# Overflow code of a mixture-of-experts layer: from sixteen branches per pair of experts to a counted loop

## The edit

The flags become two numbers for each pair: how many tiles overflow, and a word with one bit for each of them. TensorE and ScalarE load the count and run a loop (`Fori`) that many times over one copy of the body. VectorE loads the bit word once and tests the 16 bits one after the other; for a set bit it first copies the tile's 128 x 1024 bf16 activations and its gates to fixed places (`OX`, `OG3`), from which TensorE's single body reads. Semaphore values start from zero in each round: VectorE clears four of them when both others have said that they are done (`oE`), and releases them through `oP` and `oA`. A pair that overflows nowhere is skipped with no `Else` part. The weights of the pair after next are requested one unit later and no longer wait for the spill's semaphore.

```diff
-        mx_all = TMP[0:1, 0:NU + NPE]
-        ...
-        V.do(lambda v: v.reduce_max(mx_all[:, NU:NU + NPE], mx, axis=AX.X))
-        flag_tok.append(V.tick(lambda v: v.tensor_scalar(FLG[:, :], mx_all, SLOTS + 0.5, None,
-                                                         ALU.is_gt)))
+        V.do(lambda v: v.tensor_scalar(over, mx, SLOTS + 0.5, None, ALU.is_gt))
+        V.do(lambda v: v.reduce_sum(EX[0:1, 0:NPE], row(over), axis=AX.X))
+        V.do(lambda v: v.tensor_tensor(row(bits), row(over), <2**t>, ALU.mult))
+        V.do(lambda v: v.reduce_sum(EX[0:1, NPE:2 * NPE], row(bits), axis=AX.X))
+        flag_tok.append(V.tick(lambda v: v.tensor_copy(FLG[:, :], EX[0:1, 0:2 * NPE])))
...
         def tensor(e):
-            with any_of(e):
+            n = many(e)
+            with e.If_ne(n, 0):
                 for sem, v in banks_free + weights:
                     e.wait_ge(sem, v)
-                for t in range(NT):
-                    nT, nV, nS = bT + 3 * t, bV + 4 * t, bS + 2 * t
-                    with this_of(e, t):
-                        e.wait_ge(oV, nV + 1)
-                        for mm in turn_mms(p, t, OPUT) + gather_mms(t, OPUT):
-                            ins = mm(e)
-                        ...
-                        e.wait_ge(oV, nV + 4)
-                    with e.Else():
-                        e.sem_inc(oT, 3)
-            with e.Else():
-                e.sem_inc(oT, kT)
+                with e.Fori(0, n):
+                    e.wait_ge(oV, 1)
+                    for mm in turn_mms(OG3, OPUT) + gather_mms(OX, OPUT):
+                        ins = mm(e)
+                    ...
+                    e.wait_ge(oV, 4)
+                    e.sem_inc(oE, 1)
+                    e.wait_ge(oP, 1)
+                    e.sem_clear(oP)
 
         def vector(e):
-            with any_of(e):
+            n = many(e)
+            with e.If_ne(n, 0):
                 e.drain()
+                ...
+                e.reg_load(tile_reg[0], FLG[0:1, NPE + p:NPE + p + 1])
                 for t in range(NT):
-                    nT, nV, nS = bT + 3 * t, bV + 4 * t, bS + 2 * t
-                    with this_of(e, t):
-                        put_op(e, OPUT, p, t, SLOTS).then_inc(oV, 1)
-                        ...
-                        e.drain()
-                    with e.Else():
-                        e.sem_inc(oV, 4)
-            with e.Else():
-                e.sem_inc(oV, kV)
+                    e.reg_alu(tile_reg[1], tile_reg[0], 1 << t, ALU.bitwise_and)
+                    with e.If_ne(tile_reg[1], 0):
+                        one_tile(e, t)
+
+        def one_tile(e, t):
+            e.tensor_copy(OX, x1b(t))
+            e.tensor_copy(OG3, G3[:, (t * NE + 2 * p) * 3:(t * NE + 2 * p + 2) * 3])
+            put_op(e, OPUT, RK[:, t * NE + 2 * p: t * NE + 2 * p + 2], SLOTS).then_inc(oV, 1)
+            e.wait_ge(oS, 1)
+            e.reduce_sum(OGS[:, :], PS[:, MB * 512 + 128: MB * 512 + 131],
+                         axis=AX.X).then_inc(oV, 1)
+            ...
+            e.wait_ge(oT, 3)
+            for jh in range(2):
+                a = acc(t, jh * 512, (jh + 1) * 512)
+                ins = e.tensor_tensor(a, bank(OB2[jh]), a, ALU.add)
+            ins.then_inc(oV, 1)
+            e.wait_ge(oE, 2)
+            for sem in (oT, oV, oS, oE):
+                e.sem_clear(sem)
+            e.sem_inc(oP, 1)
+            e.sem_inc(oA, 1)
 
         def scalar(e):
-            with any_of(e):
+            n = many(e)
+            with e.If_ne(n, 0):
                 e.wait_ge(*back)
-                for t in range(NT):
-                    with this_of(e, t):
-                        ...
-                    with e.Else():
-                        e.sem_inc(oS, 2)
-            with e.Else():
-                e.sem_inc(oS, kS)
+                with e.Fori(0, n):
+                    ...
+                    e.wait_ge(oV, 4)
+                    e.sem_inc(oE, 1)
+                    e.wait_ge(oA, 1)
+                    e.sem_clear(oA)
...
-            if 2 * p + 5 < NE:
+        for q in range(NPE - 2):
+            if u == at_end[q] + 1:
                 for i in range(2):
-                    load_e(2 * p + 4 + i, [e_end[u], o_end[p]])
+                    load_e(2 * q + 4 + i, [e_end[u]])
```

More of the change, by code:

```diff
@@ L73, in build @@
     d_cb = nc.dram_tensor("cb", [128, 384], dt.bfloat16, kind="ExternalInput").ap()
-    d_ci = nc.dram_tensor("ci", [128, 128], dt.float32, kind="ExternalInput").ap()
+    d_ci = nc.dram_tensor("ci", [128, 144], dt.float32, kind="ExternalInput").ap()
     d_y = nc.dram_tensor("y", [TOK, D], dt.float32, kind="ExternalOutput").ap()
@@ L89, in build @@
     CB = alloc("s_CB", [128, 384], dt.bfloat16)
-    CI = alloc("s_CI", [128, 128], dt.float32)
+    CI = alloc("s_CI", [128, 144], dt.float32)
     idb, before, ones = CB[:, 0:128], CB[:, 128:256], CB[:, 256:384]
@@ L110, in build @@
     OGS = alloc("s_OGS", [128, 1], dt.float32)
-    FLG = alloc("s_FLG", [1, NU + NPE], dt.int32)
+    FLG = alloc("s_FLG", [1, 2 * NPE], dt.int32)
     EP2 = alloc("s_EP2", [128, NT], dt.float32)
@@ L613, in build, with put_op @@
     OXS, OPUT, OPT = WP[:, 3072:4096], WP[:, 4480:4608], PR[:, 4608:4736]
-    def put_op(v, dst, p, t, first):
+    OX, OG3 = WP[:, 4608:5632], WP[:, 5632:5638]
+    def put_op(v, dst, rank, first):
         return v.tensor_tensor(
@@ L619, in put_op, with turn_mms @@
             CI[:, first:first + SLOTS].unsqueeze(1).to_broadcast([128, 2, SLOTS]),
-            RK[:, t * NE + 2 * p: t * NE + 2 * p + 2].unsqueeze(2).to_broadcast([128, 2, SLOTS]),
+            rank.unsqueeze(2).to_broadcast([128, 2, SLOTS]),
             ALU.is_equal)
-    def turn_mms(p, t, m):
+    def turn_mms(gates, m):
         o = MB * 512
@@ L628, in turn_mms @@
             c = slice(i * 64, (i + 1) * 64)
-            g = (t * NE + 2 * p + i) * 3
             mms.append(lambda t_, c=c, i=i: t_.matmul(
@@ L633, in turn_mms, with gather_mms @@
             c = slice(i * 64, (i + 1) * 64)
-            g = (t * NE + 2 * p + i) * 3
-            mms.append(lambda t_, c=c, i=i, g=g: t_.matmul(
-                PS[c, o + 128:o + 131], m[:, c], G3[:, g:g + 3], start=True, stop=True,
+            mms.append(lambda t_, c=c, i=i: t_.matmul(
+                PS[c, o + 128:o + 131], m[:, c], gates[:, i * 3:(i + 1) * 3], start=True, stop=True,
                 tile_position=(0, i * 64)))
         return mms
-    def gather_mms(t, m):
+    def gather_mms(x, m):
         mms = []
@@ L646, in mm @@
                     return t_.matmul(PS[i * 64:(i + 1) * 64, o:o + 128],
-                                     x1b(t)[:, dc * 128 + i * 64: dc * 128 + (i + 1) * 64], m,
+                                     x[:, dc * 128 + i * 64: dc * 128 + (i + 1) * 64], m,
                                      start=True, stop=True, tile_position=(0, i * 64))
@@ L690, in place @@
         V.wait(xs_tok.get(u - 3))
-        p_tok[u] = V.tick(lambda v: put_op(v, put(u), p, t, 0))
+        p_tok[u] = V.tick(lambda v: put_op(
+            v, put(u), RK[:, t * NE + 2 * p: t * NE + 2 * p + 2], 0))
     def gather(u):
@@ L697, in gather @@
         claim(MB)
-        done = all_mms(turn_mms(p, t, put(u)))
+        done = all_mms(turn_mms(G3[:, (t * NE + 2 * p) * 3:(t * NE + 2 * p + 2) * 3], put(u)))
         S.wait(done)
@@ L708, in gather @@
         claim(GB + 1)
-        done = all_mms(gather_mms(t, put(u)))
+        done = all_mms(gather_mms(x1b(t), put(u)))
         S.wait(done)
@@ L758, in flags, with row @@
         cnt = CNT[:, :].rearrange("o (t p i) -> o p t i", t=NT, i=2)
-        mx_all = TMP[0:1, 0:NU + NPE]
-        mx = mx_all[:, 0:NU].rearrange("o (p t) -> o p t", t=NT)
-        V.do(lambda v: v.tensor_reduce(mx, cnt, axis=AX.X, op=ALU.max))
+        def row(ap):
+            return ap.rearrange("o (p t) -> o p t", t=NT)
+        mx, over, bits = TMP[0:1, 0:NU], OB[0:1, 0:NU], OB[0:1, NU:2 * NU]
+        V.do(lambda v: v.tensor_reduce(row(mx), cnt, axis=AX.X, op=ALU.max))
         vdrain()
-        V.do(lambda v: v.reduce_max(mx_all[:, NU:NU + NPE], mx, axis=AX.X))
+        V.do(lambda v: v.tensor_scalar(over, mx, SLOTS + 0.5, None, ALU.is_gt))
         vdrain()
-        flag_tok.append(V.tick(lambda v: v.tensor_scalar(FLG[:, :], mx_all, SLOTS + 0.5, None,
-                                                         ALU.is_gt)))
-    oT, oV, oS = mksem("oT"), mksem("oV"), mksem("oS")
-    o_end = {}
-    flag_reg = {}
+        V.do(lambda v: v.reduce_sum(EX[0:1, 0:NPE], row(over), axis=AX.X))
+        V.do(lambda v: v.tensor_tensor(
+            row(bits), row(over), CI[0:1, 128:128 + NT].unsqueeze(1).to_broadcast([1, NPE, NT]),
+            ALU.mult))
+        vdrain()
+        V.do(lambda v: v.reduce_sum(EX[0:1, NPE:2 * NPE], row(bits), axis=AX.X))
+        vdrain()
+        flag_tok.append(V.tick(lambda v: v.tensor_copy(FLG[:, :], EX[0:1, 0:2 * NPE])))
```

(92 more changed lines are left out.)

## The program it belongs to

```python
top_p, top_i = jax.lax.top_k(probs, TOP_K)          # TOP_K = 6 of 16 experts
...
gate = jnp.zeros((T, E)).at[jnp.arange(T)[:, None], flat_i].add(flat_p)
acc = jnp.maximum(jnp.sum(gate, axis=-1), EPS)
out = jnp.zeros_like(x)
for e in range(E):
    out = out + x @ expert_w[e] * gate[:, e:e + 1]  # expert_w[e] is 1024 x 1024
out = out / acc[:, None]
```

## The kernel as it stood

| what | us |
|---|---|
| median of 3 runs | 1799.45 (1798.5 to 1801.14) |
| the profiled execution, its own time | 1800.59 |
| its span, core 0 (the slowest) | 1799.0 |
| spans of cores 1 to 7 | 1792.1, 1774.9, 1757.5, 1794.2, 1730.7, 1754.5, 1791.6 |
| PE busy on core 0 | 1590.5 (88%) |
| DVE / ACT busy on core 0 | 727.2 (40%) / 1307.3 (73%) |
| instruction queue q8 | 3.52 MB, 0.8% of the DMA engines' span |

### Profiler output for the unedited kernel

How to read it: one execution, slowest core, us unless ns; L and a number is a source line. 1 busy time by engine, 2 the same in 40 slices (tenths; PEclk the granted TensorE clock), 3 DMA queues, 4 the chain that set the end, 5 groups by cost and what they waited for, 6 DMA issues and landing times.

```text
span 1799.0 us, 55343 instructions; the slowest of 8 cores (1730.7 to 1799.0 us)
## 1 busy us (share of the span) xinstructions
PE 1590.5 (88%) x23176; PEld 1002.2 (56%) x23176; DVE 727.2 (40%) x1715; ACT 1307.3 (73%) x1626; POOL 72.8 (4%) x55
## 2 busy tenths in 40 slices
PE   5999999999999999999877789999479999929896
PEld 3666555565555655656545545567346566616563
DVE  2132222222222222222167776556336565506487
ACT  2799999999999999999998755545235454415453
POOL 1000000000000000000000000000000000000056
PEclk9999999999999999999988899999789999959898
DMA  9910010100100101000310220263040404013013
GB/s 149 259 27 2 3 20 2 19 3 2 20 2 2 20 3 19 2 3 2 68 30 2 49 48 2 38 107 50 3 95 2 96 2 96 2 20 79 4 61 129
DMA packets 9910, 69.40 MB, mean 39 GB/s; under 512 B 1232, under 2 KB 1264, under 8 KB 6544
## 3 DMA queue, kind: packets, MB, share of 16 engines
q0 software_dynamic: 5008, 48.45, 15.2%
q1 hardware_dynamic: 4608, 16.78, 2.5%
HBM read 105.10 MB, written 8.39 MB: 63 GB/s over the span
## 4 chain that ended last, share of the span: by engine, by line
PE 79%; issue 8%; DVE 5%; ACT 3%; DVEq 3%; DMA 1%; ACTq 0%; POOL 0%; POOLq 0%
PE s_PS L658 25%; PE s_PS L332 14%; PE s_PS L360 14%; PE s_PS L230 9%; PE s_PS L671 6%; PE s_PS L254 6%; PE s_PS L646 4%; ACT s_PR L341 3%; DVEq L171 2%; DMA s_XT<-xs 1%; DVE s_ST L408 1%; DVE s_X1B L455 1%; DVEq L787 1%; DVE s_KV L269 0%; DVE s_ACC L396 0%
## 5 line engine op out<-in xcount | busy, mean ns | idle before, releaser
L341 ACT ACTIVATE s_PR<-s_PS 128x1024 bf16<-128x1024 f32 x1024 | 947.9, 1212 | 44.6 <-PE s_PS L332 42.1
L332 PE MATMUL s_PS<-s_KV 64*128 64x256 bf16 x4096 | 352.9, 275 | 46.1 <-ACT s_PR L341 36.8
L729 ACT ACTIVATE s_PR<-s_PS,s_GS 128x512 bf16<-128x512 f32 x256 | 175.2, 686 | 262.6 <-PE s_PS L658 151.1
L360 PE MATMUL s_PS<-s_KV,s_PR 128*128 128x65 bf16 x8192 | 347.1, 195 | 1.1 <-issue 1.1
L360 PEld LDWEIGHTS s_PS<-s_KV,s_PR 128*128 128x128 bf16 x8192 | 285.0, 98 | 111.6 <-issue 111.5
L733 DVE SCALAR_TENSOR_TENSOR s_PR<-s_PS,s_GS,s_PR 128x512 bf16<-128x512 f32 x256 | 190.9, 749 | 267.5 <-ACT s_PR L729 266.8
L332 PEld LDWEIGHTS s_PS<-s_KV 64*128 64x128 bf16 x4096 | 142.6, 94 | 242.8 <-issue 198.1
L658 PE MATMUL s_PS<-s_XT,s_WP 128*64 128x512 bf16 x2080 | 245.2, 389 | 23.3 <-issue 20.6
L658 PE MATMUL s_PS<-s_KV,s_WP 128*64 128x512 bf16 x2080 | 243.6, 387 | 21.4 <-issue 18.7
L230 PE MATMUL s_PS<-s_XT,s_WP 128*128 128x512 bf16 x768 | 209.6, 383 | 21.6 <-DMA s_XT<-xs 15.4
L242 DVE CAST s_KV<-s_PS 128x512 bf16<-128x512 f32 x96 | 66.3, 691 | 337.6 <-PE s_PS L230 308.5
(11 more groups left out here) (84 smaller groups left out, 688.0 us busy)
## 6 DMA issues: line engine op xcount, KB each, us to landing
s_XT<-ew POOLq DMA_DIRECT2D x8, 2048.0 KB, 18.9
s_KV<-ew POOLq DMA_DIRECT2D x8, 2048.0 KB, 19.3
s_XT<-xs POOLq DMA_DIRECT2D x8, 1024.0 KB, 35.8
s_ACC<-xtm SPq DMA_DIRECT2D x16, 512.0 KB, 17.7
y<-s_ACC SPq DMA_DIRECT2D x16, 512.0 KB, 2.6
s_WP<-wp POOLq DMA_DIRECT2D x7, 768.0 KB, 7.0
s_WP<-wp POOLq DMA_DIRECT2D x1, 512.0 KB, 14.5
s_WP<-wp POOLq DMA_DIRECT2D x1, 256.0 KB, 4.4
```

Of the source, the lines that this page charges most:

```text
L332: return t.matmul(PS[:, o:o + 256], kt_buf(c)[rows, (kc + k) * 128:(kc + k + 1) * 128], q_buf(c)[rows, qb * 256:(qb + 1) * 256], start=Tru ...
L341: act[n] = S.tick(lambda s: s.activation(PR[:, (n % RING) * 1024:(n % RING + 1) * 1024], PS[:, i * 1024:(i + 1) * 1024], AF.Exp, bias=-3.0 ...
L360: return t.matmul(PS[:, o:o + 65], PR[:, p:p + 128], v_buf(c)[:, v0:v0 + 65], start=(kc + k == 0 and h == 0 and q == 0), stop=(kc + k == N ...
L729: hi_tok[(u, jh)] = S.tick(lambda s, h=h, b=b: s.activation(hi(u)[:, h], bank(b), AF.Copy, bias=0.0, scale=GS[:, u % 4:u % 4 + 1]))
```

## On the chip

Run time went down by 3.5%.

| | before | after |
|---|---|---|
| median, us | 1800.3 (1798.5 to 1803.47, 4 runs) | 1737.64 (1735.25 to 1739.96, 4 runs) |
| ratio, 95% interval | | 0.965 [0.963, 0.967] |
| profiled execution, us | 1800.59 | 1736.6 |
| span of core 0, overflow in two pairs | 1799.0 | 1735.1 |
| span of core 5, no overflow | 1730.7 | 1679.0 |

What follows compares the result with a forecast made beforehand. TensorE, at 4.85 us a tile pair in the mixture stage, was taken to set the end. Two overflowing pairs at 18 us each and 5 us from skipped visits gave 1799 - 36 - 5 = 1758 us, range 1743 to 1783.

Steps and rivals of the forecast that it cites:

- what bounds the stage: Mixture stage: TensorE sets the end at 4.85 us a tile pair; overflow code interrupts its stream eight times on every core.
- the overflowing pairs: Core 0's two flagged pairs: only VectorE walks the tiles, about 25 us a pair in place of 43, 18 us gained each.
- The terms of the 25 us: Overflowing pair: walk to the tile 3 to 5 us, drain and entry 2, body 14, copies and handshake 1.5, loop 2.
- 0.6 us on each of four single visits and 3 us on the double one, 5 us in all: Visits where nothing overflows: shorter TensorE jumps were to give back these times, 5 us in the sum.
- the slow clock: After a skipped visit: TensorE's next expert product was named as slow, 5.33 us against 3.45.
- The rival for the other side: Flagged pairs: VectorE's jumps cost 1.9 us each, its walk 30 us on the chain, 1803 us; chance of slower 0.04.
- the weights' request: Next experts' weights: requested one unit later, they still have a pair's length or seven units to land.

## Looking back

### Why the prediction was wrong, and where it was right

The forecast was 1758 us with 1743 to 1783 as the range; the kernel took 1737.64. The main cause of the measured gain is the code that TensorE no longer has to jump over or walk through, and the gain passed the forecast because a skipped visit gave back all of its cost and not a small part. Of core 0's 63.9 us, 35.6 came from the two pairs with an overflowing tile and 28 from visits that overflow nowhere.

**Right: what bounds the stage.** TensorE's stream of 4.85 us units sets the time and the overflow code interrupts it. After the change the units run on without a gap at six of eight visits on a core that never overflows.

**Right: the overflowing pairs.** I held that TensorE's walk over 16 branches cost some 31 us and that VectorE's walk in its place would cost little: 43 us down to 25 for a pair, 36 us for two. Measured with the slow unit after them, they went from 45.7 and 45.8 us to 29.5 and 26.4: 35.6 us. Counted as the forecast counts, from TensorE's stop to its next normal product, it was 43.9 and 43.8 us before and 27.0 and 23.7 after. VectorE skips a tile in 0.26 us, with some longer ones 0.44 us each on the way to the first overflowing tile, where 0.4 was estimated. The terms of the 25 us add up to 22.5 to 24.5 as they stand. The walk to the tile took 5.9 us in the first pair and 2.2 in the second where 3 to 5 was allowed, and the body 16.5 and 15.2 us where 14 was taken, so part of the close agreement is luck: errors that cancel. That TensorE's walk was the cost is read from the trace: its idle time goes with the number of branches, 26.88 us ahead of the 14th tile and 4.02 after it, 13.65 ahead of the 7th and 14.25 after it. No run put the walk back alone.

**Wrong: the step that failed is the term "0.6 us on each of four single visits and 3 us on the double one, 5 us in all".** Measured: 28 us, of which 19.7 from the four single visits (2.4 forecast) and 8.3 from the double one (3 forecast; the two add up to 5.4, which the sum took as 5). No row stood behind the 0.6 us: it says that a jump over a sixteenth of the code keeps four fifths of its price. The runs show two kinds of jump instead. Over one body, 60 matmuls and their weight loads, TensorE's jump takes 0.8 us from flag load to flag load, and its queue of products does not run empty; over four bodies it takes 3.8 us and over sixteen 4.0, its products stop for about 2.8 us, and the next ones mostly run at 1.2 GHz for a while (5.33 us for a unit's products that otherwise take 3.45). With 15 copies of the body that are never run put back into TensorE's stream alone, the kernel rose from 1738 to 1775 us and core 5 from 1680.0 to 1716.3, against 1720.6 for the kernel before on the same chip. With 3 such copies the kernel took 1770.0 us and core 5 about 1717. The change brought every skipped single visit from the second kind to the first, so it gave back the whole visit, idle time and slow clock together.

The Trainium skill offers a mechanism, in "Runtime: NRT & Kernel Launch", section Instruction fetch mechanics: code is fetched in 16 KiB blocks of 256 instructions, and "a taken branch whose target isn't in the current 2-page window forces a DMA fetch of the target page before execution can continue". By that rule it is the block that decides and not the distance, and the trace agrees so far as it goes: a stretch of about 120 instructions was free, 480 cost core 5 as much as 1,920, and a packet of the instruction queue q8 carries 16.4 KB on average. That queue moved 3.33 MB in 203 packets on core 5 before and with 3 unused copies, 3.15 MB in 192 after. The count is no proof: it stayed at 192 with 480 unused activations on ScalarE, whose jump then took 4.7 us. That a missing block is what TensorE waits for is argued from this and not seen in a record of its own; what the runs show is the price by the length of the stretch.

**Wrong by omission: the slow clock, a part of the same term.** The prediction named a 5.33 us product after a skipped visit in place of 3.45 and gave none of it back. On core 0 the product after the four single visits took 0.2, 1.9, 3.1 and 1.9 us more than 3.45, 7.0 of the 19.7 us. The first visit kept full speed though TensorE had stood idle as long as at the others, as the chain of waits of core 0 before shows:

```profile
1155.87 3.26 issue
1159.13 3.64 PE s_PS L658 x32
```

So an idle time of 3 us mostly brought the slow clock and not always. It went with the idle time: on core 5 the granted clock around two single visits was 0.86 and 0.83 before and is 1.00 after.

**The rival for the other side**, 1803 us, was that VectorE's jumps would cost 1.9 us a tile, since its bodies got longer. They cost 0.26 us, with a few of 1.0 to 1.2 us more, 0.44 us each over the 13 that were measured in a row. A long jump of VectorE exists, 4 us over its 16 bodies, but TensorE has work queued behind it: it shows only in the double visit, and with the two visits one unit apart the kernel took 1733.9 us in place of 1737.6.

**Right: the weights' request.** The prediction took weights requested one unit later to land in time. The request one unit later hurt nothing. Alone, in the kernel before, it brought the time to 0.9974 [0.9957, 0.9992] of what it was.

**Open:** about 4 of core 5's 40.6 us did not come back with the unused code in TensorE's stream. ScalarE's shorter jump and the missing `Else` parts are both candidates: 480 unused activations on ScalarE cost the kernel 2 to 5 us but core 5 in most runs nothing, and the `Else` parts were not tried alone. The weights' request is hardly one: moved alone in the kernel before, it left core 5 at 1722.0 us against 1720.6.

### What to carry to other kernels

Code that is jumped over is not free, and here its price was a step somewhere between 60 and 240 matmuls with their weight loads: keep the rarely run branch of the engine that sets the pace short, here one copy of the body, by a counted loop over fixed buffers, and let an engine with slack do the choosing. To see which kind of jump a kernel has, free or dear, look for issue pieces ahead of the pacing engine at each branch and compare the distance between two register loads that stand on either side of one. Count with an idle gap of TensorE also the slower products after it, and count gaps from the starts of whole units, not from the longest pieces of a list.

### What the runs showed of the hardware

- A taken jump over about 60 matmuls and their weight loads cost TensorE nothing visible (0.8 us from load to load); over 240 it took 3.8 us, over 960 it took 4.0 us without and 5.4 us in the kernel before, which has an `Else` part behind it. ScalarE: 0.7 us with 120 unused activations, 4.7 us with 480. VectorE over its 16 bodies: 4.0 us, hidden in single visits and not in two back to back, where the gain from pulling them apart was 3.9 us on core 5.
- An idle time of TensorE of 2.8 to 3 us was in most visits followed by a product of about 5.33 us in place of 3.45, part of it at half clock; at the first visit of core 0 it was followed by one of 3.64 us. Without the idle time the clock stayed at 1.00 for the whole stretch.
- A register test and branch on VectorE took 0.26 us a tile (0.44 with the long ones among 13 in a row), one with a flag load from SBUF 0.63 us.
